# Up projections of the gated feed-forward: three split fp32r products replaced by one plain fp32 product

### Which function is being tuned?

```python
def _L0_ffn_ref(x, W1, W2, W3):
    up_gate = jnp.einsum('bsd,hd->bsh', x, W1)      # D = 256 -> H = 1024
    up_lin = jnp.einsum('bsd,hd->bsh', x, W3)
    hidden = jax.nn.silu(up_gate) * up_lin
    hidden = fwht(hidden)
    out = jnp.einsum('bsh,dh->bsd', hidden, W2)
    return out
```

### What was edited?

The weights are loaded into one fp32 buffer, `w13`, and are not split; the transposed activations are copied once, to `x1T` in fp32. A step of the up projections has four plain fp32 matmuls in place of twelve fp32r ones. The steps F.6 and F.7 (splitting the weights) and the VectorE half of A.tr (`a_x1lo`) are gone. The products of the attention heads are left as they were.

```diff
-        w13hi = sb("w13hi", [P, 2, DT, HID], F32R)
-        w13raw = lent("w13raw", [P, 2, DT, HID])
-        w13lo = sb("w13lo", [P, 2, DT, HID], F32R)
-        x1hi = sb("x1hi", [P, DT, L], F32R)
-        x1lo = sb("x1lo", [P, DT, L], F32R)
+        w13 = sb("w13", [P, 2, DT, HID])
+        x1T = sb("x1T", [P, DT, L])
...
-        FIRST = """F.0 A.u0 F.1 F.2 A.u1 F.3 A.u2 A.vT F.4 A.real F.5 F.6 A.imag A.mix A.back A.out A.ln1
-                   A.ln2 A.tr F.7""".split()
+        FIRST = """F.0 A.u0 F.1 F.2 A.u1 F.3 A.u2 A.vT F.4 A.real F.5 A.imag A.mix A.back A.out A.ln1
+                   A.ln2 A.tr""".split()
...
-            def w13_upper(q):
-                act.wait_ge(s_wb[q], 16)
-                nc.scalar.activation(w13hi[:, q, :, :], w13raw[:, q, :, :], ACT.Copy).then_inc(i_w13hi, 1)
...
-                nc.scalar.activation(x1hi[:, :, :], halves(bank[0]), ACT.Copy).then_inc(S["a_x1hi"], 1)
+                nc.scalar.activation(x1T[:, :, :], halves(bank[0]), ACT.Copy).then_inc(S["a_x1T"], 1)
...
-                pe.wait_ge(i_w13, 2)
+                for loaded in s_wb:
+                    pe.wait_ge(loaded, 16)
...
                 for q in range(2):
-                    for n, (w, v) in enumerate(((w13hi, x1hi), (w13hi, x1lo), (w13lo, x1hi))):
-                        for c in range(DT):
-                            last = mm(halves(bank[1 + h % 2])[:, q, :], w[:, q, c, h * P:(h + 1) * P], v[:, c, :],
-                                      start=c + n == 0, stop=c == DT - 1 and n == 2)
+                    for c in range(DT):
+                        last = mm(halves(bank[1 + h % 2])[:, q, :], w13[:, q, c, h * P:(h + 1) * P], x1T[:, c, :],
+                                  start=c == 0, stop=c == DT - 1)
                 last.then_inc(S["b_full"], 1)
...
-            def w13_rest(q):
-                dve.wait_ge(i_w13hi, q + 1)
-                V.tensor_tensor(w13lo[:, q, :, :], w13raw[:, q, :, :], w13hi[:, q, :, :].bitcast(F32), ALU.subtract)\
-                    .then_inc(i_w13, 1)
...
-            def a_x1lo(b):
-
-                at(dve, "a_x1hi", b, 1, 1)
-                V.tensor_tensor(x1lo[:, :, :], halves(bank[0]), x1hi[:, :, :].bitcast(F32), ALU.subtract)\
-                    .then_inc(S["a_x1T"], 1)
```

More of the change, by code:

```diff
@@ L237, in mixed_kernel @@
         i_dve, i_pool, i_pe, i_act = (sem("i_" + n) for n in ("dve", "pool", "pe", "act"))
-        i_w13hi, i_w13 = sem("i_w13hi"), sem("i_w13")
         i_w2 = sem("i_w2")
@@ L246, in mixed_kernel @@
         i_bout = sem("i_bout")
-        names = """a_full a_free a_u a_conv a_vT a_vtok a_Vr a_Yr a_Yi a_yx a_ln a_x1hi a_x1T a_dve a_pool a_var
+        names = """a_full a_free a_u a_conv a_vT a_vtok a_Vr a_Yr a_Yi a_yx a_ln a_x1T a_dve a_pool a_var
                    a_rstd a_kept a_Vi b_full b_free b_th b_g b_h b_ln b_x2T b_dve b_pool b_var b_rstd
@@ L363, in _ @@
             for q, src in enumerate((w1, w3)):
-                sp.dma_start(w13raw[:, q, :, :], src).then_inc(s_wb[q], 16)
+                sp.dma_start(w13[:, q, :, :], src).then_inc(s_wb[q], 16)
             for dst, src in ((wqv_sb[:, :, :], wqv), (wg_sb[:, :, :], wgate)):
@@ L543, in _ @@
                      **{f"C.s{n}": lambda b, n=n: c_exp(b, n) for n in range(4)}}
-            steps.update({f"F.{6 + q}": lambda _, q=q: w13_upper(q) for q in range(2)})
             layers(act, steps)
@@ L1265, in _ @@
                      "A.u2": lambda b: a_conv(b, 2), "A.imag": a_Yr, "A.mix": a_Yi, "A.back": a_yx, "A.ln1": a_ln, "A.ln2": a_ln2,
-                     "A.tr": a_x1lo, "B.ln1": b_ln, "B.ln2": b_ln2, "C.qv": c_q, "C.q": c_split, "C.qt": c_ktc,
+                     "B.ln1": b_ln, "B.ln2": b_ln2, "C.qv": c_q, "C.q": c_split, "C.qt": c_ktc,
                      "C.p1": lambda b: c_y(b, 0), "C.p3": lambda b: c_y(b, 1), "C.den": c_rden,
@@ L1270, in _ @@
                      **{f"B.up{h}": lambda b, h=h: b_h(b, h) for h in range(HT)}}
-            steps.update({f"F.{6 + q}": lambda _, q=q: w13_rest(q) for q in range(2)})
             layers(dve, steps, w2_back)
```

### Where does the old version spend its time?

How to read it: one execution, slowest core, us unless ns; L and a number is a source line. 1 busy time by engine, 2 the same in 40 slices (tenths; PEclk the granted TensorE clock), 3 DMA queues, 4 the chain that set the end, 5 groups by cost and what they waited for, 6 DMA issues and landing times. The chain is left out here.

```text
span 711.9 us, 10471 instructions
## 1 busy us (share of the span) xinstructions
PE 535.3 (75%) x3382; PEld 387.9 (54%) x3382; DVE 457.2 (64%) x1399; ACT 236.6 (33%) x463; POOL 337.8 (47%) x396
## 2 busy tenths in 40 slices
PE   3537888999999999999999997975633177670594
PEld 1325776767768668668668756643222155450362
DVE  3774655957987987987977977466424074550186
ACT  1211503525616615615616523522511043330000
POOL 2904303205115716716716717618463447777375
PEclk9568999999999999999999999896765587985698
DMA  9999930000000200200200200119000356652892
GB/s 346 355 274 319 385 121 1 0 1 1 1 1 0 81 17 0 87 8 0 89 6 0 85 0 7 59 47 355 25 12 4 111 167 203 214 180 103 353 406 74
DMA packets 46117, 80.08 MB, mean 113 GB/s; under 512 B 4438, under 2 KB 36258, under 8 KB 45568
## 3 DMA queue, kind: packets, MB, share of 16 engines
q1 hardware_dynamic: 35248, 57.14, 24.2%
q0 software_dynamic: 7680, 17.22, 6.8%
q10 hardware_dynamic: 3152, 5.26, 2.0%
HBM read 38.67 MB, written 45.68 MB: 118 GB/s over the span
## 5 line engine op out<-in xcount | busy, mean ns | idle before, releaser
L1476 POOL DMA_INDIRECT xdisp<-send,slots x96 | 99.1, 1032 | 31.1 <-issue 31.1
L492 ACT ACTIVATE store_c<-ps 128x1024 f32<-128x1024 f32 x64 | 61.3, 1025 | 58.3 <-PE ps L770 58.0
L1493 POOL DMA_INDIRECT routed<-mix_gy,mix_where x64 | 62.3, 973 | 34.6 <-issue 17.4
L713 PE MATMUL ps<-w_sb,hT 128*128 128x256 f32 x256 | 61.9, 392 | 2.2 <-DVE hT L1083 2.2
L702 PE MATMUL ps<-x1hi,w13hi 128*128 128x256 f32 x256 | 60.4, 317 | 3.3 <-DVE hT L1083 3.1
L1416 POOL TENSOR_TENSOR rstdA<-mvA,ln_eps 128x2 f32<-128x2 f32 x8 | 1.6, 195 | 127.7 <-DVE mvA L991 127.7
L1441 POOL TENSOR_TENSOR rs<-rs,mhalf 128x20 f32<-128x20 f32 x16 | 56.7, 3558 | 0.6
L713 PEld LDWEIGHTS ps<-w_sb,hT 128*128 128x128 f32 x256 | 48.1, 194 | 15.0 <-issue 5.0
L630 PE MATMUL ps<-xT,win 128*128 128x256 f32 (+1 forms) x192 | 53.4, 426 | 3.4 <-ACT uc L428 1.2
L873 PE MATMUL ps<-ident_sb,mix_gx 128*128 128x128 f32 x128 | 22.7, 335 | 42.4 <-DMA mix_gx<-xdisp 42.4
L702 PE MATMUL ps<-x1lo,w13hi 128*128 128x256 f32 x256 | 51.8, 284 | 0.0
(11 more groups left out here) (221 smaller groups left out, 1221.9 us busy)
## 6 DMA issues: line engine op xcount, KB each, us to landing
routed<-send SPq DMA_DIRECT2D x1, 12288.0 KB, 82.4
mix_wex<-routed SPq DMA_DIRECT2D x8, 1536.0 KB, 8.9
xdisp<-send SPq DMA_DIRECT2D x1, 8832.0 KB, 48.8
mix_gx<-xdisp SPq DMA_DIRECT2D x16, 552.0 KB, 4.5
mix_wex<-in_wexp SPq DMA_DIRECT2D x1, 6144.0 KB, 19.7
xtok<-in_x SPq DMA_DIRECT2D x1, 2048.0 KB, 17.8
w13raw<-in_w SPq DMA_DIRECT2D x2, 1024.0 KB, 20.8
out<-mix_lnE ACTq DMA_DIRECT2D x8, 256.0 KB, 2.2
```

The lines of the kernel that those rows point to most:

```text
L492: nc.scalar.activation(prob[n % 2][:, 2 * p:2 * p + 2, :], ps[:, 3 + 2 * p:5 + 2 * p, :], ACT.Exp)\
L713: last = mm(halves(bank[1])[:, t, :], hT[:, h, t * P:(t + 1) * P], w2_sb[:, h, :], start=h == 0, stop=h == HT - 1)
L1476: Gp.indirect_dma_start(out=xdisp, out_offset=bass.IndirectOffsetOnAxis(ap=slots[:, t, k:k + 1], axis=0), in_=send[:, t, :], in_offset=Non ...
L1493: Gp.indirect_dma_start(out=routed, out_offset=bass.IndirectOffsetOnAxis(ap=where[:, j, i:i + 1], axis=0), in_=gy[:, j % YBUF, i, :], in_o ...
```

### How fast was the old version?

| | before |
|---|---|
| time, median of 3 (lowest to highest) | 716.29 us (714.33 to 717.79) |
| profiled execution, its own time | 713.67 us |
| span of the profile | 711.9 us |
| PE busy | 535.3 us (75%) |
| DVE busy | 457.2 us (64%) |
| ACT busy | 236.6 us (33%) |
| up products, records of fp32r matmuls | 3 x 256 |
| A.u products (96 in the program), records of plain fp32 matmuls | 192 |

### What happened to the run time?

Slower: a run takes 0.83% more time than it did.

| | before | after |
|---|---|---|
| time, median of 13 (lowest to highest) | 715.78 us (714.33 to 718.06) | 722.22 us (719.15 to 723.96) |
| ratio, 95% interval | | 1.0083 (1.0069 to 1.0096) |
| profiled execution, its own time | 713.67 us | 723.96 us |
| span | 711.9 us | 722.1 us |
| PE busy | 535.3 us | 557.6 us |

The change makes the kernel slower by 6.4 us. The spans of the two profiled executions lie 10.2 us apart: that of before (713.67 us) is faster than all its 13 runs, that of after is the slowest of its 13. So a difference between the traces is not yet a difference between the kernels.

The account below looks back on a forecast made before the run. TensorE was taken to set the loop's pace, busy 49.84 of 53.00 us a turn. From 716.3 us, plus 13 for longer steps, minus 6.5 absorbed, minus 2.4 in the first batch: 720.4, say 720.0 us, range 713.0 to 727.0.

Parts of the forecast that it names:

- two terms of the sum: Loop: longer up steps, 13 us added in all, and idle time absorbed or saved, 6.5 us taken off.
- That TensorE and not VectorE sets a turn: Loop: TensorE sets the pace, busy for 49.84 us of a 53.00 us turn, VectorE for 44.12 us.
- The strongest way to the other side: Loop: VectorE's chain of waits sets a turn, longer steps vanish, near 708 us; faster by over 0.5% had chance 0.13.
- The growth of a step: Up steps in the loop: each of 64 grows by about 0.2 us, 13 us in all, at most some 17 us.
- The idle time absorbed: Loop waits for qpad, KT and x1lo: 0.8 us a turn absorbed or saved, 6.5 us over eight turns.
- The first batch: Weight splitting goes; the first subtraction, holding VectorE for 2.29 us before the spectrum, ends about 2.4 us of the path.
- the second subtraction: Weight splitting in the first batch: it overlaps the Hadamard products, so removing it gives nothing.

### Why was the prediction right?

It said 720.0 us, in a range of 713.0 to 727.0 us, with slower by over 0.5% as the likeliest outcome (0.47). The time is 722.22 us, 6.4 us over before (ratio 1.0083). The mechanism was right; that the number came so near is in part luck, since two terms of the sum were too small and nearly cancel.

**The main cause** of the loss is the price of the product on TensorE. One plain fp32 matmul of 256 columns takes 1.73 / 4 = 0.43 us at the full clock, one fp32r matmul 1.44 / 12 = 0.12 us. An up step of four plain matmuls therefore takes longer than one of twelve fp32r matmuls, 1.73 against 1.44 us, and TensorE is what sets the turns of the loop. The kernel before with nothing changed but this form, all splitting kept, took 726.73 us against 716.51 us, ratio 1.0138 (1.0093 to 1.0183).

The Trainium skill, "FP8 and Floating Point Precision", TensorE Precision Notes, says that true fp32 takes four passes through the array. If an fp32r matmul is counted as one pass, which is an assumption of mine, four passes against three make an estimated ratio of 1.33. The steps here measure 1.20 (1.73 against 1.44 us): a single fp32r matmul costs more than a quarter of a plain one (0.12 against 0.43 us). The direction agrees, and the measured ratio decides.

**That TensorE and not VectorE sets a turn** was read from busy times of 49.84 and 44.12 us in 53.00 us, and held. A fourth fp32r product in each step, 3.84 us more of TensorE's time a turn, made the turn 2.03 us longer and the kernel 15.9 us slower (732.43 against 716.51 us). VectorE's subtractions taken out of the kernel before, 8.1 us of VectorE's busy time (457.2 to 449.1 us), gave 715.55 against 716.18 us, ratio 0.9993 (0.9968 to 1.0018). The strongest way to the other side, that VectorE sets a turn and the longer steps vanish in TensorE's idle time, for some 708 us, wasn't there.

**The growth of a step** was put at 0.2 us, 1.6 us a turn. It was taken from the spacing of a step of the new shape in the profile before, A.u (1.64 us), less that of a split up step (1.44 us). Deep in fp32 work an up step now takes 1.73 us, so the growth is 0.29 us a step or 2.3 us a turn. The 1.64 us were too short because they ended at the start of an fp32r matmul: followed by an fp32 matmul, the same A.u step takes 1.82 us after the change (326.41 to 328.23). A.u and the up step behind it took 3.25 us together and take 3.55 us. By TensorE's busy time the growth is less, 1.88 us a turn.

**The idle time absorbed** was put at 0.8 us a turn, for the waits that TensorE has behind up steps, for the queries and keys that VectorE prepares (qpad, KT), and for the wait for x1lo, the rest of the activations, which goes. The idle time of TensorE fell by 0.88 us a turn; with a growth of 2.3 us by starts and a turn longer by 1.00 us, some 1.3 us were absorbed, since a wait costs more than the idle time that the profile lists for it (0.60 us for a listed 0.43 us at qpad). The places were right: fp32 in the last four steps alone, those ahead of the two waits, lengthened the turn by 0.33 us, and in the first four alone by 0.80 us. For x1lo less was saved than said: of 0.25 us 0.15 us stayed as issue, and taking VectorE's subtractions away shortened a turn by 0.10 us. The total times of the kernels with fp32 in one half of the steps were equal (721.82 and 721.74 us), and the part of that which lies outside the loop is not settled.

**The first batch** was credited with 2.4 us, for the splitting of the weights, which is done once, the first of its two subtractions ahead of the inverse transform. The idle time of TensorE ahead of that transform did fall, from 10.08 to 7.92 us, and was 10.08 us again with the splitting put back into the changed kernel. How much of it reaches the end is open: put back, the splitting cost 1.6 us by the medians (723.86 against 722.22 us), with intervals that overlap. The first A.u of the second batch started 1.65 us later in that trace (71.73 against 70.08 us). There the second subtraction, which was said to give nothing, held TensorE for 0.15 us.

The sum, then: a turn was forecast to grow by 1.64 - 0.8 = 0.84 us and grew by 1.00 us. By starts it was 2.3 - 1.3 = 1.0 us, so that the first term was 0.7 us too small and the second 0.5 us. The sum forecast 4.1 us more in all, 6.5 us for eight turns less the 2.4 us of the first batch, and 6.4 us were measured: the 2.4 us may have been too large.

**What stays open.** The form of the product alone cost 10.2 us and the whole change 6.4 us. The 3.8 us between them should be what the splitting gave back. But VectorE's subtractions taken out of the kernel before gave 0.6 us, and the splitting of the weights put back cost 1.6 us. The intervals of the two losses overlap, so part of the 3.8 us may be variation from run to run.

The two profiles also differ by 4.5 us behind the last addition of stage B (B.ln1), where no up step runs (240.0 and 244.5 us), with the granted clock at 0.79 against 0.76 in the last 112 and 116 us. There the kernels of the experiments took 243.2 to 243.7 us where all up steps are longer, 240.9 us with fp32 in the first four alone, 243.7 us in the last four alone, and 241.0 us without the subtractions. So some of it may come with the longer steps, by a way that nobody traced, and some is variation: single profiles can't tell.

### What carries over to other kernels?

Count the time of a product on TensorE, not the matmuls: at 256 columns, three fp32r products in place of one fp32 product were cheaper on TensorE here (1.44 against 1.73 us a step). Ask, too, whether the engine that does the splitting sets the pace: here it was VectorE, busy for 44.12 of 53.00 us, and taking its part of the splitting away gave nothing that could be measured. Before such a change, find a step of the new shape in the old profile (here A.u) and read its spacing where its own kind follows it: in front of an fp32r matmul it read 1.64 us, in front of an fp32 one 1.82 us. Longer steps filled waits behind them, so the loss was smaller than the extra work: 1.88 us more busy time a turn became 1.00 us.

### What did the runs show of the hardware that was not expected?

The same steps can run at either of the granted clock's two levels, 2.4 or 1.2 GHz, from one execution to another. The eight records of A.out in the first batch stand for four plain fp32 matmuls. In the profile before they ran at a granted clock of 1.00:

```profile
57.82 1.97 PE L675 MATMUL ps<-wout,pr 128*128 128x256 f32 x8 [0.83 <-DVE pr L1051]
```

and in the profile after at 0.50:

```profile
56.86 3.75 PE L667 MATMUL ps<-wout,pr 128*128 128x256 f32 x8 [0.83 <-DVE pr L1037]
```

It isn't the change that does it. The kernel before with plain fp32 in the first four up steps alone has the same steps as before up to this point, and 3.75 us too, at 0.50. With plain fp32 in the last four up steps alone it has 1.97 us, at 1.00. In these two and in the profile before, TensorE had been idle for the same times: 0.83 us just ahead, and 10.08 us a few microseconds earlier.

So in the profile of after, 1.8 us were lost to the level of the clock, where the first batch had gained 2.1 us, and the work ahead of that gain, in which the two programs have the same steps, had ended 1.0 us later (the last product of the forward transform, L645, began at 43.23 in place of 42.23 us). A single pair of profiles can't price the first batch. The Trainium skill, "TensorE: Matmul & The Clock Gate", The HAM clock gate, says that the clock's rise at the start of a kernel comes at a moment that varies from run to run. These rows show a variation of that kind some 57 us into the program, at 1.8 us.
